# Expert products of 128 held columns cut into four products of 32 held columns on four column groups

### What is the reference?

```python
logits = jnp.einsum('bsd,de->bse', x, gate_w) + gate_b
probs = jax.nn.softmax(logits, axis=1)
vals, idx = jax.lax.top_k(probs, K)                      # K = 2 of E = 8
h = jax.nn.relu(jnp.einsum('bsd,edo->ebso', x, w1) + b1[:, None, None, :])
h = jax.nn.relu(jnp.einsum('ebso,eop->ebsp', h, w2) + b2[:, None, None, :])
y = jax.nn.relu(jnp.einsum('ebso,eop->ebsp', h, w3) + b3[:, None, None, :])
onehot = jax.nn.one_hot(idx, E, dtype=x.dtype)
w_tok = jnp.einsum('bske,bsk->bse', onehot, vals)
ind = onehot.max(axis=2)
v = jnp.einsum('ebso,bse->eo', y, w_tok)
out = jnp.einsum('bse,eo->bso', ind, v)
```

### What does the change do?

Each expert product is issued as four products. Product f holds the 32 columns `m * 128 + f * 32` and following of the same weight block, streams the same 128 tokens, and writes partitions 32f to 32f+31 of the same PSUM block, which places it on column group f of the array. The four are issued one behind the other inside the loop over k; accumulation over k, the waits, the loads and the evictions stay as they were. HPC is 4, HD is 32, P is 128, C is 4, and `group(f)` is `slice(f * HD, (f + 1) * HD)`.

```diff
                             rhs = xh[:, i % 2, :, k, :] if l == 0 else into[l][:, i % 2, k, :]
-                            mm = nc.tensor.matmul(acc(n)[:, m, :], w[:, n % SLOTS, k, m * P:(m + 1) * P],
-                                                  rhs, start=k == 0, stop=k == C - 1,
-                                                  skip_group_check=True)
+                            for f in range(HPC):
+                                mm = nc.tensor.matmul(acc(n)[group(f), m, :],
+                                                      w[:, n % SLOTS, k, m * P + f * HD:m * P + (f + 1) * HD],
+                                                      rhs, start=k == 0, stop=k == C - 1,
+                                                      skip_group_check=True)
                     mm.then_inc(made, 1)
```

### Where does the old version spend its time?

One profiled execution on the slowest core, in us unless ns is written; L12 is line 12 of the kernel. 1 busy time (PEld: TensorE's weight loads), 2 busy tenths in 40 slices (PEclk: granted clock), 3 DMA queues, 4 the chain that ended last, 5 costly groups with the idle time before them and its releaser, 6 DMA issues. The chain is left out here.

```text
span 996.2 us, 19309 instructions
## 1 busy us (share of the span) xinstructions
PE 920.9 (92%) x7627; PEld 740.7 (74%) x7627; DVE 455.6 (46%) x1034; ACT 331.8 (33%) x846; POOL 249.7 (25%) x306
## 2 busy tenths in 40 slices
PE   5999999989998979999999989999888899999994
PEld 5977776666775634579999989987765578999532
DVE  3973454224443548012323343245367631656576
ACT  3422323235553124111221222234286621121374
POOL 5451111022555207000000000004074403000265
PEclk9999999989999979999999999997979998999996
DMA  9993000245631907249999999920040032981001
GB/s 256 381 349 115 2 2 2 100 157 195 240 126 69 337 1 261 54 149 314 296 302 345 309 323 336 349 71 5 18 140 3 2 120 99 306 269 43 1 17 50
DMA packets 84937, 162.27 MB, mean 163 GB/s; under 512 B 16611, under 2 KB 28404, under 8 KB 80240
## 3 DMA queue, kind: packets, MB, share of 16 engines
q1 hardware_dynamic: 82528, 156.80, 48.1%
q0 software_dynamic: 2320, 4.25, 1.4%
HBM read 129.05 MB, written 31.97 MB: 162 GB/s over the span
## 5 line engine op out<-in xcount | busy, mean ns | idle before, releaser
L2106 PE MATMUL ps<-ffn_h,ffn_w 128*128 128x128 f32 x1280 | 147.3, 275 | 2.0 <-DMA ffn_w<-in_L_ffn_w_dram 1.9
L2106 PEld LDWEIGHTS ps<-ffn_h,ffn_w 128*128 128x128 f32 x1280 | 144.8, 192 | 2.8 <-DMA ffn_w<-in_L_ffn_w_dram 2.8
L2106 PE MATMUL ps<-ffn_xh,ffn_w 128*128 128x128 f32 x640 | 76.6, 279 | 4.0 <-DVE ffn_xh L2177 2.2
L2106 PEld LDWEIGHTS ps<-ffn_xh,ffn_w 128*128 128x128 f32 x640 | 74.7, 195 | 5.0 <-issue 2.9
L2185 DVE TENSOR_SCALAR ffn_h<-ps,tile_bias 128x128 f32<-128x128 f32 x80 | 22.5, 344 | 107.7 <-PE ps L2106 107.7
L2142 ACT ACTIVATE ffn_y<-ffn_y 128x128 f32<-128x128 f32 x80 | 23.8, 298 | 120.3 <-DVE ffn_y L2209 120.3
L2241 POOL TENSOR_TENSOR ffn_gates<-ffn_gates_raw,tile_expert 128x32 f32<-128x32 f32 x20 | 4.9, 251 | 232.7 <-DMA ffn_gates_raw<-expert_rows 166.8
L1418 POOL TENSOR_TENSOR ctx_low<-shelf,ctx_high 128x1024 fp32r<-128x1024 f32 (+2 forms) x24 | 42.9, 1818 | 66.7 <-ACT ctx_high L1371 33.5
L1526 PE MATMUL ps<-x_qT,ctx_ct 128*128 128x100 f32 (+1 forms) x384 | 46.4, 284 | 2.3 <-PEq L137 2.0
L1526 PEld LDWEIGHTS ps<-x_qT,ctx_ct 128*128 128x128 f32 (+1 forms) x384 | 45.0, 197 | 3.7 <-issue 3.2
L2828 POOL TENSOR_TENSOR att_e<-att_e,decay 100x400 f32<-100x400 f32 x32 | 32.7, 1032 | 44.9 <-DVE att_e L2679 44.9
(11 more groups left out here) (461 smaller groups left out, 2092.3 us busy)
## 6 DMA issues: line engine op xcount, KB each, us to landing
ffn_w<-in_L_ffn_w_dram SPq DMA_DIRECT2D x60, 1024.0 KB, 9.2
shelf<-in_ctx_dram SPq DMA_DIRECT2D x12, 1280.0 KB
expert_rows<-nothing SPq DMA_DIRECT2D x1, 14820.0 KB, 49.5
context_turned<-ctx_ct SPq DMA_DIRECT2D x8, 1444.0 KB, 7.1
ctx_ct<-context_turned SPq DMA_DIRECT2D x8, 1444.0 KB, 12.0
ctx_lent<-in_ctx_dram SPq DMA_DIRECT2D x4, 1280.0 KB
x_wo<-in_L_xattn_Wo_dram SPq DMA_DIRECT2D x1, 2048.0 KB, 8.2
x_wv<-in_L_xattn_Wv_dram SPq DMA_DIRECT2D x1, 2048.0 KB, 12.9
```

Source lines behind the costliest of these rows:

```text
L2106: mm = nc.tensor.matmul(acc(n)[:, m, :], w[:, n % SLOTS, k, m * P:(m + 1) * P], rhs, start=k == 0, stop=k == C - 1, skip_group_check=True)
```

### How long did it take before?

| | |
|---|---|
| time, median of 3 runs | 994.3 us (987.32 to 995.39) |
| span of the profiled execution | 996.2 us |
| its mean granted TensorE clock | 0.956 of full speed |
| TensorE matmuls busy | 920.9 us, 92% of the span, 7627 records |
| TensorE weight loads busy | 740.7 us, 7627 records |
| VectorE, ScalarE, GpSimd busy | 455.6, 331.8, 249.7 us |
| DMA queue q1 | 156.80 MB, 48.1% of 16 engines |
| instruction queue q8 | 60 packets, 0.98 MB |

### What did the forecast say?

The prediction took TensorE, bound by streaming, to limit the expert stage. Its sum was 1920 rounds x 0.8 ns = 1.5 us slower, 0.15%, giving 996 us, between 986 and 1028, with chance 0.55 for within 1%.

### Faster or slower?

The kernel now needs 8.6% more time.

The kernel with the change took 1076.03 us (1074.2 to 1082.36, 4 runs) against 992.5 us before (the median with a fourth run, 990.69 us, beside the three of the table): ratio 1.0858, 95% interval 1.0813 to 1.0902. It is slower by 8.6%.

A forecast was written before the change was run, and what follows sets the result against it.

The forecast's parts named there:

- TensorE bounds the stage: Expert stage: TensorE busy all 50 us of the window shown, so longer or shorter rounds of products reach the kernel's end directly.
- four narrow streams run side by side: Expert products: four column groups stream at once, a round taking 112.5 ns against 111.7 ns for one wide record, 1.5 us slower.
- a gain of over 1%: Expert products: needs a record's whole fixed cost, some 4 to 5 ns in 1920, to vanish; chance 0.13.
- a short burst: 32 narrow records from 738.69 to 739.40 us, 22.2 ns each with 100 columns, used to price the expert stage's rounds.
- The slow way: Expert stage: issue or instruction fetch fails to sustain four times the instructions; 245.8 us instead of 214.5, kernel about 1026 us; chance 0.32.
- the clock: Expert stage: TensorE taken as running at full clock in the window shown, with no time added for a lower clock.

### Why was the prediction wrong?

**The main cause.** TensorE's instructions came in blocks of 256, each one 16 KB packet of the instruction queue. The change made 15,360 loads and matmuls of 3840, and TensorE then used up a block in about 3.5 us in place of 14 us, while each new block had to come through DMA engines that were carrying a 1 MB weight every few microseconds. TensorE stood still for 60.9 us in 39 pauses, each after a multiple of about 128 pairs of a load and a matmul, with no semaphore that the profile shows behind it; each ended 1.2 to 1.6 us after such a packet. With narrow products kept and the weight loads cut to 16 KB, the kernel took 1003.9 us in place of 1076.03: some 72 of the 83 us hang on the transfers beside the instruction fetch. With half as many instructions (two products of 64 columns) and all the transfers, it took 992.77 us, and no pause for instructions was seen: a block then lasts 7.0 us, and the slowest block of the changed kernel came 6.8 us after the one before it (595.99 to 602.74 us).

**Right: TensorE bounds the stage.** The prediction took it as the engine whose every nanosecond reaches the end. The expert stage grew from about 225 us (438 to 663) to about 304 us (438 to 742), 79 us, and the span by 76.1 us.

**Right, and a little too cautious: four narrow streams run side by side.** The prediction scaled the products of 100 columns seen elsewhere in the trace to 112.5 ns for a round of four and expected to lose 1.5 us on 1920 rounds. Without pauses a round takes about 109 ns, 2.5 ns less than the wide record, so the products alone would have gained about 5 us. The trace shows the four side by side: their starts are 7 ns apart, and 89 ns pass from the last of one round to the first of the next. The prediction's remark that a gain of over 1% needs the whole fixed cost of a record, 4 to 5 ns, is off by its own figures: 111.7 ns less 128 columns at 0.845 ns leaves 3.5 ns, which is 6.8 us on 1920 records, 0.7%. The page "TensorE: Matmul & The Clock Gate" of the Trainium skill (section "Wait — 56ns, not 53.3ns?") puts the least distance of matmul starts at about 25 ns, however few moving columns. Here 27.1 ns is a mean of three distances of 7 ns and one of 89, so on column groups that distance is no floor.

**Wrong: a short burst was taken as the pace of the whole stage, and the supply of instructions was left out of the forecast.** The forecast of 996 us took a burst of 32 narrow records in the second attention, at full clock, as the pace of 7680. Such a burst is 64 instructions, a quarter of a block, and the stretch around it in the kernel before was a light one:

```profile
730.00:760.00 30.00, 26.89 (x516) 18.81 (x516) 20.00 (x39) 21.43 (x64) 17.35 (x21) 0.91 0.10 33
```

516 matmuls in 30 us are 7.4 us for the 128 of a block, and the DMA engines were busy for 0.10 of the time. A stage of 7680 records in a row at full pace is 60 blocks. The page before had what was needed to cost it: 60 instruction packets and 0.98 MB for all of 7627 loads and 7627 matmuls, so 16 KB for about 256 instructions; a unit of 128 narrow records, 3.6 us at most, would need one block; and a weight took 9.2 us from issue to landing on the same DMA engines. The slow way was named, with 1026 us and a chance of 0.32, but priced by a slower burst (32 ns a record), not by the supply of blocks; between pauses a record took 27.1 ns, and the kernel ended 50 us above that price. Measured, a block took about 304 / 60 = 5.1 us on average, of which TensorE's work is 3.5.

**A smaller term put at nothing: the clock.** In the profiled runs the mean granted clock of the expert stage was 0.99 before (225 us) and 0.94 after (304 us). Time lost to it, as if all of it were worked, is 304 x 0.06 - 225 x 0.01 = 16 us, an estimate and an upper one, since some of it falls into pauses. What it cost in the time of the kernel is not shown: over the whole execution the clock was 0.946 in the profiled run, the fastest of the four at 1074.2 us, and 0.955, 0.950 and 0.956 in the others, at 1076.3, 1082.36 and 1075.76 us. In one such stretch after the change the clock is at its lower level of 1.2 GHz, after a pause of 2.22 us (matmuls busy, clock, DMA share, GB/s):

```profile
485.90:489.40 3.50, 3.50 (x76) 0.51 0.50 190
```

67 records after that pause took 3.24 us; 67 records after the pause that ended at 495.64 us, at 2.4 GHz (granted clock 1.00), took 2.06 us.

**The sum.** 60.9 us of pauses, some 9 us more because each pause is counted from the modelled end of a matmul (39 x 0.24 us, a record's 0.27 less the 0.03 between starts), up to 16 us of clock, less 5 us of faster products and 3.7 us of waits for weights that the stage had before and no longer has: up to 77 us, an estimate, beside the 79 us by which the stage grew.

**How a block comes.** The packet records of the trace show what the transfers delay. Where two pauses stand one block apart, the packet between them began 1.1 to 4.3 us after the first was over; with the weight loads cut to 16 KB it was 1.0 to 1.8 us, and 3.2 and 3.3 us in two cases beside a 1 MB load. The packet itself lasted 0.9 to 1.9 us in the one and 0.9 to 1.5 us in the other, and the block started 1.2 to 1.6 us after it in both. So it is the time ahead of the packet that grows. This order fits a block that is asked for when the one before it starts; the request itself is not in the trace, so that is inferred.

The page "Runtime: NRT & Kernel Launch" of the Trainium skill (section "Instruction fetch mechanics") says that instructions are refilled in 16 KiB blocks of 256 through a DMA queue of the sequencer; the rows agree, at 16 KB and 256 instructions in a packet. It also says that the fetch is hidden because issue is slower than the refill; by that rule there would have been no pauses and a time of about 988 us, an estimate: 992.5 less the 5 us of faster products. Here a load and a matmul left every 27 ns, 13.6 ns an instruction, and the fetch showed in 39 pauses; the measurement decides. The page "DMA: Bandwidth & Descriptors" of the Trainium skill (section "Queues, rings and completion order") says that a DMA engine takes the queues in turn, packet by packet, which would put an instruction block behind a weight packet. No run here shows at which engine a block waited.

**Left open.** With the weight loads cut to 16 KB the narrow products took 1003.9 us and the wide ones 991.67. Of these 12 us the trace shows 9.6 us as waits on "issue", the longest beside a 1 MB load. The short ones of 0.3 us end 1.2 to 1.6 us after a packet as the long ones do, and from 473.8 to 498.4 us of the same run blocks followed one another without any, so they are late blocks and not a cost of every block change. Without pauses the narrow products would stand 5 us below the wide ones and not 12 above, so some 17 us have to be found: from start to start, with those too short to show as idle time, the trace's late block changes add up to 18 us in 32. How many blocks TensorE holds ahead was not tried.

### What carries over to other kernels?

Before a product is split into more instructions, divide the instructions of the stage by 256 and ask whether a 16 KB block can arrive in the time that 256 of them now last, beside the transfers of that stage: here 7.0 us a block was enough at a DMA share of 0.96, 3.5 us was far too short beside the full weight loads (a share of 0.70), and even with the weight loads cut to 16 KB it left 9.6 us of pauses. A pause named "issue" that returns after the same count of instructions, whatever the work is, is the sign of it. A short burst elsewhere in the trace prices the array, but not the supply of instructions to a long run.

### What did the runs show of the hardware that was not expected?

Column groups used in turn gave slightly more than one wide product of the same streams: 3.49 us in place of 3.57 us for a unit, with two groups of 64 and, between pauses, with four of 32; the starts on the four groups were 7 ns apart. TensorE, fully busy at a DMA share of 0.96 with 7.0 us a block, lost 10.5 of 50 us to pauses at 3.5 us a block, though the instruction queue itself took only 1.3% of the DMA engines' time: what counted is when a block arrived, not its bytes. Without weight loads beside it a block took about 3.4 us from the start of the one before, an estimate from 1.0 us to the packet, 1.0 us of packet and 1.4 us to the first matmul.
